# Mamba block: ScalarE asks by name for the function set that holds exponential and logarithm

### Which function is being tuned?

```python
xz = x @ W_in
x_e, z = split(xz, 2)
xc = silu(causal_conv(x_e, conv_w) + conv_b)
x_dbl = xc @ W_x                       # 64 columns of delta_r, 16 of B, 16 of C
delta = softplus(delta_r @ W_dt + b_dt)
A = -exp(A_log)
deltaA = exp(delta[..., None] * A)     # 16 states
deltaB_x = delta[..., None] * B * xc
H = scan over tokens: H = deltaA * H + deltaB_x
y = (einsum('bldn,bln->bld', H, C) + xc * D) * silu(z)
out = y @ W_out
```

### Which lines change?

A call that names the set is placed ahead of the first exponential, and one behind each of the 8 Silu activations. No activation, wait or buffer is changed.

```diff
             @block.scalar
             def _(act):
+                logs_and_exps = "natural_log_exp_and_others"
+                nc.scalar.preload_act_table_set(logs_and_exps)
                 act.wait_ge(weights.loaded, 16 * weights.loads)
                 nc.scalar.activation(Aneg[:, :, :], Aneg[:, :, :], ACT.Exp).then_inc(s["r_ok"], 1)
...
                     nc.scalar.activation(act_in[:, v % 2, :, :], pre[:, :, :], ACT.Silu).then_inc(s["silu_ok"], 1)
+                    nc.scalar.preload_act_table_set(logs_and_exps)
```

### What did one profiled run look like?

One profiled execution on the slowest core, in us unless ns is written; L12 is line 12 of the kernel. 1 busy time (PEld: TensorE's weight loads), 2 busy tenths in 40 slices (PEclk: granted clock), 3 DMA queues, 4 the chain that ended last, 5 costly groups with the idle time before them and its releaser, 6 DMA issues. The chain is left out here.

```text
span 2373.4 us, 38520 instructions
## 1 busy us (share of the span) xinstructions
PE 1809.2 (76%) x12076; PEld 1049.3 (44%) x12076; DVE 1701.7 (72%) x2332; ACT 1285.4 (54%) x2501; POOL 1138.7 (48%) x1397
## 2 busy tenths in 40 slices
PE   3788888864326999346888888888888888576994
PEld 2466666664203666232333333333333332544773
DVE  3477777786625999659999998988899994542443
ACT  2688888883202333113666666666666666221442
POOL 2488888884174777224433333333333330355442
PEclk9799999986567999666999999999999999687997
DMA  5233333334111111345555455544554440211224
GB/s 207 83 97 95 95 95 95 95 95 158 50 53 33 44 43 43 89 159 159 155 153 155 128 155 153 167 130 151 156 159 144 138 127 21 74 38 50 59 59 132
DMA packets 256319, 254.79 MB, mean 107 GB/s; under 512 B 25177, under 2 KB 214426, under 8 KB 255866
## 3 DMA queue, kind: packets, MB, share of 16 engines
q1 hardware_dynamic: 247482, 234.49, 32.9%
q0 software_dynamic: 8640, 17.84, 2.2%
HBM read 148.61 MB, written 103.65 MB: 106 GB/s over the span
## 5 line engine op out<-in xcount | busy, mean ns | idle before, releaser
L2184 ACT ACTIVATE at_prob<-at_T 128x512 f32<-128x512 f32 x1024 | 555.5, 596 | 296.1 <-PE at_T L2098 224.9
L2247 DVE TENSOR_REDUCE at_part<-at_S 128x2 f32<-128x1024 f32 x512 | 614.8, 1221 | 21.5 <-PE at_S L2075 10.3
L381 POOL TENSOR_TENSOR all_XN<-mb_h,mb_Crep 128x1024 f32<-128x1024 f32 x128 | 301.5, 2369 | 72.5 <-DVE mb_h L578 70.0
L2170 PE MATMUL at_AC<-at_prob,a_Vg 128*32 128x512 f32 x2048 | 275.3, 609 | 0.2
L1988 POOL TENSOR_TENSOR a_slab<-a_slab,at_qe 128x288 f32<-128x288 f32 (+1 forms) x128 | 85.4, 667 | 260.9 <-DMA a_slab<-skew 256.0
L1981 POOL COPY at_qe<-at_qe 128x508 f32<-128x508 f32 x128 | 77.5, 606 | 248.5 <-ACT at_qe L2204 247.8
L2246 DVE TENSOR_TENSOR at_S<-at_S,a_slab 128x400 f32<-128x400 f32 (+4 forms) x320 | 152.6, 477 | 49.1 <-PE at_S L2075 29.5
L2075 PE MATMUL at_S<-a_KL,a_Q 64*128 64x512 bf16 (+3 forms) x768 | 131.3, 339 | 72.1 <-DVE at_part L2247 38.1
L2098 PE MATMUL at_T<-all_ident,a_slab 128*128 128x128 f32 x1024 | 184.4, 293 | 0.0
L474 ACT ACTIVATE mb_ub<-mb_uT,mb_BT 128x256 f32<-128x256 f32 x352 | 149.2, 496 | 38.6 <-DVE mb_uT L542 38.6
L703 PE MATMUL mb_Y<-all_ident,all_XN 128*128 128x128 f32 x1024 | 146.5, 297 | 28.5 <-POOL all_XN L381 28.4
(11 more groups left out here) (286 smaller groups left out, 3913.8 us busy)
## 6 DMA issues: line engine op xcount, KB each, us to landing
skew<-at_qe SPq DMA_DIRECT2D x128, 400.0 KB, 3.0
a_slab<-skew SPq DMA_DIRECT2D x96, 400.0 KB, 3.6
mb_Crep<-mamba_bc SPq DMA_DIRECT2D x128, 256.0 KB, 3.2
mb_Brep<-mamba_bc SPq DMA_DIRECT2D x40, 256.0 KB
ffn_rows<-all_zero SPq DMA_DIRECT2D x18, 520.0 KB, 5.5
e_xs<-ffn_rows SPq DMA_DIRECT2D x142, 65.0 KB, 1.8
a_Q<-qk_parts SPq DMA_DIRECT2D x64, 96.0 KB
a_KL<-qk_parts SPq DMA_DIRECT2D x64, 96.0 KB
```

The lines of the kernel that those rows point to most:

```text
L381: pool.tensor_tensor(hc[:, t % NK, :, :], h[:, t % NH, :, :], Crep[:, t % NC:t % NC + 1, :].broadcast_to([P, C, W]), ALU.mult).then_inc(s[ ...
L2170: last = pe.matmul(AC[STRIP * h:STRIP * (h + 1), :], Vg[:, x // 2 % 2, kt, h, :], prob[:, (32 * x + 4 * p + h) % NPROB, :], start=(p == 0) ...
L2184: nc.scalar.activation(prob[:, g % NPROB, :], T[:, m % 3, :], ACT.Exp).then_inc(s["t_done"], 1)
L2247: dve.tensor_reduce(part[:, q % 2, half, h:h + 2], S[:, n % 2, :, :], AX, ALU.max, negate=True).then_inc(s["s_done"], 1)
```

### How long did it take before?

| what | before |
|---|---|
| time, median of 3 runs | 2376.49 us |
| time of the profiled execution | 2375.15 us |
| its span | 2373.4 us |
| mean granted TensorE clock | 0.893 |
| ScalarE busy | 1285.4 us (54%) |
| VectorE busy | 1701.7 us (72%) |
| GpSimd busy | 1138.7 us (48%) |
| TensorE busy | 1809.2 us (76%) |
| busy in 335 to 390 us (Mamba, 55 us): TensorE, VectorE, ScalarE, GpSimd | 48.30, 40.06, 48.02, 46.14 us |

### What was expected?

No engine is full in the Mamba block: GpSimd, ScalarE and VectorE hand the bound to one another, ScalarE's chain around softplus. 2.2 us a unit, about 18 us: 2376.5 - 18 = 2358.5 us; predicted 2358, range 2353 to 2367 us.

### What happened to the run time?

The edit saved 0.95% of the run time.

| what | before | after |
|---|---|---|
| time, median | 2377.31 us (4 runs, 2376.29 to 2380.82) | 2356.94 us (4 runs, 2352.47 to 2360.31) |
| ratio after / before | | 0.9905, 95% interval 0.9883 to 0.9926 |
| the profiled execution, its span | 2375.15, 2373.4 us | 2360.31, 2358.6 us |
| ScalarE busy | 1285.4 us | 1263.8 us |
| mean granted TensorE clock | 0.893 | 0.892 |

The kernel is 20.4 us faster by the medians, 17.6 to 27.8 us by the interval. Behind the Mamba block the two traces take the same time, 2373.4 - 572.8 = 1800.6 us and 2358.6 - 558.8 = 1799.8 us. The profiled execution of after was the slowest of its four.

The account below looks back on a forecast made before the run.

Parts of the forecast that it names:

- The count of loads: Mamba block: 17 loads expected, 16 leaving (8 at the logarithm, 8 at exponentials), 20.5 us of ScalarE; activations at old durations.
- The way to a slower kernel: Mamba block: builder keeps its 33 loads, 9 named ones add 11.5 us, about 2387 us; chance of slower 0.03.
- Both loads on the path: Softplus stretch: taking 2.57 us from ScalarE's chain leaves about 0.5 us of the scan's 3.12 us idle time.
- The size: Mamba block's 8 units: a gain of 2.2 us a unit, about 18 us in all.
- What is given back: Some of 2.57 us a unit returns where GpSimd or TensorE limits next, and in the last unit; no separate size.

### Why was the prediction right?

The measured 2356.9 us lies 1.1 us from the forecast of 2358 us, inside its range of 2353 to 2367. That it lies so near is in part luck: medians of the changed kernel scatter with TensorE's clock, and the gain, forecast as 18 us, was 20.4 us.

**The main cause.** Each of the 8 units (512 tokens each) of the Mamba block had a table load ahead of the logarithm and one ahead of the next decays, both on ScalarE's chain from softplus to the decays for which VectorE's scan waits. The change takes these 16 loads of 1.283 us out, 20.5 us of ScalarE. With both put back in the changed kernel, the time was 2379.2 us, equal to the kernel before (ratio 0.9999, interval 0.9986 to 1.0011). With one of them put back it was 2365.9 or 2366.9 us, where the kernel before took 2382.6 us beside them. These are gains of 16.8 and 15.7 us, but at a higher granted clock than before; at equal clock they are 10.3 and 8.9 us, near half of the 17.4 us that the whole change gains so (estimates, from one slope of 1.0 us for 0.001 of clock fitted to all 61 runs), whichever load it was.

**The count of loads** was forecast as 17 instead of 33, with activations at their old durations. The trace shows 17, and decays of 710 ns (711 before). The way to a slower kernel, that the builder would keep its own loads beside the named ones, did not happen.

**Both loads on the path**: the forecast was that a scan which idled 3.1 us for the decays would idle about 0.5 us. Around the same softplus the first trace of the changed kernel has it idle 0.41 us, and GpSimd behind it 0.43 us instead of 3.14. That this scan comes so near is luck: in a second trace of the same program it idles 1.70 us. The saving is divided differently from unit to unit between this wait and the scan's wait for TensorE just ahead of it; their sum fell from 6.80 to 4.30 us a unit, by 2.5 of the 2.57 us that left. Place is what made the loads dear: 8 loads added where ScalarE waits 5.5 us for the turned u left the block's end at 558.4 us (558.8 in the changed kernel, with nearly the same falls of the clock), while 8 on the chain moved it to 561.6 and 563.4 us. The block's end alone would not show this, as it scatters by 8 us; the idle sum does, at 4.31 us with the loads in idle time and at 5.29 and 5.61 us with them on the chain.

**The size** of 2.2 us a unit and 18 us in all was near. From traces, two with the loads on the chain and three without, the block is 17.6 us shorter; the timed medians say 20.4 and 23.1 us in two comparisons, with intervals that reach down to 17.6 and 18.1 us. The 3 to 5 us between traces and medians go with TensorE's clock: the runs of the changed kernel had a mean granted clock of 0.891 to 0.898, those of the kernel before 0.885 to 0.894, and over all runs 0.001 of it goes with 1.0 us. At equal clock the gain is 17.4 us by that estimate. Whether the change itself raises the clock is not shown. One program scatters too: two traces of the changed kernel ended the block at 558.8 and 550.6 us. A steady unit lasted 59.1 us before (two traces with the loads) and 56.8 us after (three without), so it gained 2.2 us, as forecast.

**What is given back** was put on GpSimd or TensorE as the next limit and on the last unit. The steady units give back 0.3 us each by their length (2.2 of 2.57 us) and next to nothing in the scans' idle time, and from the last Silu to the block's end 112.2 us became 110.6, which is 1.6 of 2.57 us; what limits there was not tested. The place that gave back most was the first softplus, ahead of the first stride, which the prediction counted like any other. (Softplus is the function log(1 + exp) for which exponential and logarithm are needed.) There two loads left the chain and a third moved into idle time, a term that the forecast did not have; together they are 3 x 1.283 = 3.85 us. But from the start of the first Silu to the first decays the trace shows 28.23 us before and 27.31 us after, a gain of 0.92 us. ScalarE waits there for TensorE's small matmuls. The windows of 5 us before,

```profile
65.00:70.00 5.00, 5.00 (x22) 2.74 (x21) 0.00 (x0) 0.79 (x2) 0.00 (x0) 0.84 0.30 69
```

and after,

```profile
65.00:70.00 5.00, 5.00 (x19) 3.79 (x17) 0.00 (x0) 0.79 (x2) 0.00 (x0) 0.50 0.28 83
```

show TensorE's granted clock at 0.84 and at 0.50 there, that is at 1.2 GHz throughout after the change. Before it, 16 matmuls took 1.85 us, after it 3.43 us, and softplus began 17.02 us behind the start of Silu instead of 13.97.

```profile
73.71 1.08 ACT L460 ACTIVATE mb_pre<-mb_G 128x512 f32<-128x512 f32 x2 [6.44 <-PE mb_G L657]
76.44 1.08 ACT L463 ACTIVATE mb_pre<-mb_G 128x512 f32<-128x512 f32 x2 [7.79 <-PE mb_G L660]
```

These lines, of before and of after, are the wait, 7.79 us where it was 6.44. Of the six traces of kernels with a load right behind the first Silu five show 17.0 us and one 13.7; the two without it show 14.0 us. So the load alone doesn't bring the lower clock about, and what does stays open.

### What carries over to other kernels?

Count table loads by line in the profile and ask of each what waits for the instruction behind it; here a load ahead of work that another engine waits for cost 1.1 us or more of its 1.28, and one in front of a longer wait cost nothing that a trace shows. Where a loop alternates between functions, name a set that holds all of them once, and put the load that must remain in idle time. Before a difference of a few microseconds between two traces is read, take a second trace of one of them, and compare the mean granted clock of the runs before their times.

### What did the runs show of the hardware?

- A load of the set that is already active takes as long as any other: both loads put back name the resident set, 8 times each, and take 1283 ns each.
- A load costs its 1283 ns and next to nothing around it. Before the change the exponential of softplus ended at 238.93 us, the load ran from 238.94, and the logarithm began at 240.24 us:

```profile
237.87 1.06 ACT L462 ACTIVATE mb_pre<-mb_pre 128x1024 f32<-128x1024 f32 x1
238.94 1.28 ACT L464 ACT_TABLE_LOAD   x1
240.24 1.06 ACT L464 ACTIVATE mb_pre<-mb_pre 128x1024 f32<-128x1024 f32 x1
```

  The Trainium skill, "ScalarE: Activation LUTs", section "What ACT_TABLE_LOAD costs", gives the same 1283 ns and, on top of it, about 1380 ns of drain for every switch to a different set. The trace agrees with the first figure; the second is not seen here, neither between these instructions nor in the 2.5 us of scan idle that two loads less were worth.
- The same page, section "Table sets: the hidden batching unit", says that one set holds both the logarithm and the exponential, so that the two need one load. The changed kernel agrees, with no load from one Silu to the next but the named one (17 in the block). In the kernel before the program named no set, and exponential and logarithm each came with a load of their own (33).
- Two calls in a row for the same set gave one load in the trace (8 for 16 calls); calls with activations between them gave one each (24 for 24).
- The time of an unchanged program scatters by several microseconds, and TensorE's granted clock goes with it: one kernel took 2348.57 us at a mean of 0.901 and 2365.04 us at 0.890, and units of 56.4 to 56.5 us and of 57.7 to 57.9 us stand in one trace.
